# Expert routers: the router weights held and the tokens streamed through four column groups, and the copy of x moved into the choice of experts

## The chip, the cores and the metric

The kernel runs on one core of a Trainium2 chip, in one launch of about 4.6 ms. The time is the device time of an execution in microseconds. Its engines are TensorE (PE in the profile, its weight loads PEld), VectorE (DVE), ScalarE (ACT), GpSimd (POOL) and SyncE (SP), which here only issues DMAs. Each engine runs its own list of instructions in order; semaphores tie them together.

## The reference, cut to what matters

The reference is a stack of layers on 8192 tokens (8 x 1024) of 256 features. A mixture-of-experts layer comes twice: first of all, and again after the attention.

```python
def _L0_ffn_ref(x, Wr, br, W_up, b_up, W_down, b_down):
    n_tok, E = 8192, 8;  k = n_tok // E
    logits = xf @ Wr + br                       # xf: the normalized tokens, Wr: 256 x 8
    Sm = softmax(logits, axis=-1)
    G_t, idx_t = top_k(Sm.T, k)                 # each expert takes its 1024 best tokens
    mid = silu(tokens @ Wu + bu)                # tokens = xf[idx]
    out = mid @ W_down + b_down
    y = zeros_like(xf).at[idx].add(G[..., None] * out)
x = x + 0.5 * _L0_ffn_ref(_layernorm(x), ...)   # layer 1
x = x + _L0_attn_ref(_layernorm(x), ...)        # attention, 16 heads
x = x + 0.5 * _L0_ffn_ref(_layernorm(x), ...)   # layer 3, the same weights
# then channel mix, a state-space layer, channel mix
```

## The kernel before, in words

Each expert layer (moe, line 134) is three stages, one after the other, with a barrier between them: moe_router (m1r and m2r in the tile names), moe_choose (m1c, m2c) and moe_ffn (m1f, m2f).

**The router** works on batches b = 0 to 7 of 1024 tokens, held as 8 tiles (LT) of 128 tokens on the partitions and 256 features. For each batch SP loads x (1 MB) into one of five buffers (load), stores it unchanged to x_out (store; the experts' results are added to x_out later), and stores the normalized tokens to xn_dram, named table in the profile (store_normed, 1 MB). VectorE takes the statistics (stat, line 365), aggregates them (gathered, 373), POOL raises the variance to the power -1/2 (rstds, 281 and 285), VectorE normalizes (normed, 383). PE turns the normalized tiles (turn, 320: four blocks k of 4 transposes of 128x128), ACT copies each block out of PSUM to xT (264), features now on the partitions. PE multiplies for the logits (logits, 327): the 128 tokens of a tile are the weights, and the 8 columns of Wr move. In f32 each matmul is two instructions: 8 tiles x 2 halves of the features x 2 = 32 a batch. VectorE adds br and puts the sum into the tile logit (390).

PE's order is written out in USES: for each batch b the four blocks of transposes, then (second layer) the heads of batch b+2, then the logits. Each use takes the next of eight PSUM banks in turn, and waits until the use eight places before it is released (released): a block of transposes by ACT's copy, heads by VectorE's sum, logits by VectorE's add. VectorE's order for each b is normed(b+1), stat(b+2), gathered(b+2), logits(b).

In the second layer (front) the router also finishes the attention: PE multiplies the heads by w_out (heads, 312, four quarters k a batch), POOL adds the bias to x (biased, 275, 4.5 us, started right behind the power of the batch two before), VectorE adds the heads (summed, 354) ahead of the statistics, and this sum is what is stored to x_out. There the stores can't leave the stage.

**The choice** takes the softmax, regroups it through two DMAs from SP and two from ACT (regroup, 464), and finds each expert's threshold in 30 steps of VectorE and PE (545 to 555). Then it works out the slots of the chosen tokens (up to 600). SP also stores the gates beside the normalized tokens (471). The stage ends when all engines are at its barrier, SP behind its last store.

**The experts' stage** gathers the rows by those slots, multiplies, and adds the results to x_out by indirect DMAs.

Of the kernel before, what the change touches and what calls it, by code (L numbers as in the profile page):

```python
# [18 lines left out]
P = 128  # L19
# [114 lines left out]
def moe(nc, tag, x_in, x_out, xn_dram, Wr, br, Wup, bup, Wdown, bdown, consts, front=None):  # L134

    with ExitStack() as ctx:
        a = Pool_(nc, ctx, tag)
        logit = a.sb("logit", [P, TILES, E])
        slots = a.sb("slots", [P, E, 8], i32)

        fixed = [("ident", [P, P], fp32), ("same16", [P, P], fp32), ("below16", [P, P], fp32), ("pcol", [P, 1], fp32),
                 ("trow", [P, 512], bf16)]
        fixed = {n: a.sb(n, shape, dt) for n, shape, dt in fixed}
        moe_router(nc, tag + "r", x_in, x_out, xn_dram, Wr, br, consts, logit, fixed, front)
        moe_choose(nc, tag + "c", xn_dram, logit, slots, **fixed)
        moe_ffn(nc, tag + "f", x_out, xn_dram, Wup, bup, Wdown, bdown, consts, slots)


def moe_router(nc, tag, x_in, x_out, xn_dram, Wr, br, consts, logit, fixed, front):

    with ExitStack() as ctx:
        a = Pool_(nc, ctx, tag)
        NX, NO, NN, NPS = 5, 4, 3, 8
        ident = a.sb("ident", [P, P])
        wr = a.sb("wr", [P, DH, E])
        brb = a.sb("brb", [P, E])
        neg_half = a.sb("neg_half", [P, LT])  # L160
        xt = [None if front and u == 0 else a.sb(f"xt{u}", [P, LT, D]) for u in range(NX)]
# [9 lines left out]
        bn_ready, stats_ready, veps_ready, rstd_ready = (a.sem(n) for n in ("bn_ready", "stats_ready", "veps_ready", "rstd_ready"))  # L171
        xn_ready, t_ready, xT_ready = a.sem("xn_ready"), a.sem("t_ready"), a.sem("xT_ready")
        l_ready, logit_ready = a.sem("l_ready"), a.sem("logit_ready")
        fixed_loaded = a.sem("fixed_loaded")
        if front:

# [21 lines left out]
        with nc.Block() as block:  # L198
            @block.sync
            def _(sp):  # L200
                def load(b):
                    u = b % NX
                    if b >= NX:

                        sp.wait_ge(x_stored[u], 16 * (b // NX))
                        sp.wait_ge(xn_ready, LT * (b - NX + 1))
                    sp.dma_start(xt[u][:, :, :], rows(x_in, b)).then_inc(x_loaded[u], 16)

# [3 lines left out]
                    sp.dma_start(o[b % NO][:, :, :], oT.rearrange("b (h p) t -> b p h t", p=P)[b]).then_inc(o_loaded[b % NO], 16)  # L212

                def store(b):
                    if front:
                        sp.wait_ge(y_ready, 4 * (b + 1))
                    else:
                        sp.wait_ge(x_loaded[b % NX], x_loads(b))
                    sp.dma_start(rows(x_out, b), xt[b % NX][:, :, :]).then_inc(x_stored[b % NX], 16)

                def store_normed(b):
# [9 lines left out]
                if front:  # L231
                    for b in range(2, NO):
                        load_heads(b)
                store(0)
                store(1)
                store_normed(0)
                for b in range(B):
                    if front and b + NO < B:
                        load_heads(b + NO)
                    if b + 2 < B:  # L240
                        store(b + 2)
                    if b + 1 < B:
                        store_normed(b + 1)
                    if b + NX < B:
                        load(b + NX)
                for u in range(NX):
                    sp.wait_ge(x_stored[u], 16 * len(range(u, B, NX)))
                for u in range(NN):
                    sp.wait_ge(xn_stored[u], 16 * len(range(u, B, NN)))

            @block.scalar
            def _(act):
                act.dma_start(ident[:, :], consts["ident"]).then_inc(ident_loaded, 16)
                act.dma_start(wr[:, :, :], Wr.rearrange("(h p) e -> p h e", p=P)).then_inc(wr_loaded, 16)
                act.dma_start(brb[:, :], br.rearrange("(o e) -> o e", o=1).to_broadcast([P, E])).then_inc(wr_loaded, 16)
                for n, dst in fixed.items():
                    act.dma_start(dst[:, :], consts[n]).then_inc(fixed_loaded, 16)
                for b in range(B):
                    if b >= 2:
                        act.wait_ge(l_ready, b - 1)  # L260
                    for k in range(4):
                        h, q = k // 2, k % 2
                        act.wait_ge(t_ready, 4 * b + k + 1)
                        act.copy(xT[b % 2][:, h, q * BANK:(q + 1) * BANK], bank(b, "t", k)[:, :]).then_inc(xT_ready, 1)
                act.wait_ge(fixed_loaded, 16 * len(fixed))

            @block.gpsimd
            def _(pool):
                pool.memset(neg_half[:, :], -0.5).then_inc(fills_ready, 1)
                pool.wait_ge(fills_ready, 1)  # L270

                def biased(b):
                    if b:
# [22 lines left out]
            def _(pe):  # L296
# [25 lines left out]

                def logits(dst, b):
                    pe.wait_ge(xT_ready, 4 * (b + 1))
                    for t in range(LT):
                        for h in range(DH):
                            ins = pe.matmul(dst[:, t * E:(t + 1) * E], xT[b % 2][:, h, t * P:(t + 1) * P], wr[:, h, :],
                                            start=(h == 0), stop=(h == DH - 1))
                    ins.then_inc(l_ready, 1)

                if not front:
                    pe.wait_ge(ident_loaded, 16)
                for i, (b, kind, k) in enumerate(USES):
                    if i >= NPS:
                        released(*USES[i - NPS])
                    if kind == "o":
                        heads(ps[i % NPS], b, k)
                    elif kind == "t":
                        if front and b == 0 and k == 0:
                            pe.wait_ge(ident_loaded, 16)  # L340
                        turn(ps[i % NPS], b, k)
                    else:
                        if b == 0:
                            pe.wait_ge(wr_loaded, 32)
                        logits(ps[i % NPS], b)

            @block.vector
            def _(dve):
# [37 lines left out]
                def logits(b):  # L386
                    if b == 0:
                        dve.wait_ge(wr_loaded, 32)
                    dve.wait_ge(l_ready, b + 1)
                    dve.tensor_tensor(logit[:, b * LT:(b + 1) * LT, :],  # L390
                                      bank(b, "l", 0)[:, 0:LT * E].rearrange("p (t e) -> p t e", e=E),
                                      brb[:, :].rearrange("p (o e) -> p o e", o=1).to_broadcast([P, LT, E]),
                                      ALU.add).then_inc(logit_ready, 1)

                stat(0)
                gathered(0)
# [3 lines left out]
                for b in range(B):  # L400
                    if b + 1 < B:
                        normed(b + 1)
                    if b + 2 < B:
                        stat(b + 2)
                        gathered(b + 2)
                    logits(b)


def moe_choose(nc, tag, xn_dram, logit, slots, ident, same16, below16, pcol, trow):

    with ExitStack() as ctx:
# [40 lines left out]
        pos_ready, posT_ready = a.sem("pos_ready"), a.sem("posT_ready")  # L454
        hot_ready, rows_ready, idx_ps, idx_copied, out_ps = (a.sem(n) for n in ("hot_ready", "rows_ready", "idx_ps", "idx_copied", "out_ps"))
        lo_ready = a.sem("lo_ready")
        d_step = a.sem("d_step")
        STEPS = 30

        with nc.Block() as block:  # L460
# [6 lines left out]
            def _(sp):  # L467
                for h in (0, 2):
                    regroup(sp, h)
                sp.wait_ge(s_ready, 1)  # L470
                sp.dma_start(xn_dram.rearrange("(t p) r -> p t r", p=P)[:, :, D:ROW],
                             Srow[:, :, :]).then_inc(s_stored, 16)
                sp.wait_ge(s_stored, 16)

            @block.scalar
# [2482 lines left out]
```

## Time and profile before

| | us |
|---|---|
| median of 3 runs (4619.96 to 4630.18) | 4627.76 |
| the profiled execution | 4629.27 |
| its span | 4627.6 |
| first router (0 to 97.8), first choice (97.8 to 214.3) | 97.8, 116.5 |
| second router (1779.9 to 1909), second choice (1909 to 2025) | 129.1, 116.0 |

| stretch (us) | PE busy | DVE busy | ACT busy | POOL busy | granted clock | DMA share |
|---|---|---|---|---|---|---|
| 0 to 97.8 | 73.87 | 49.07 | 19.93 | 15.54 | 0.73 | 0.79 |
| 97.8 to 214.3 | 37.82 | 68.88 | 8.31 | 0.00 | 0.56 | 0.04 |
| 1779.9 to 1909 | 118.23 | 90.57 | 18.49 | 51.19 | 0.82 | 0.74 |
| 1909 to 2025 | 37.81 | 68.92 | 8.31 | 0.00 | 0.57 | 0.04 |

Over the whole span PE is busy 88%, VectorE 66%, ACT 50% and POOL 51%. These shares are means over stages with different limits. The granted clock is the share of full speed that TensorE was allowed: 1.00 is 2.4 GHz, 0.50 is 1.2 GHz, and a value between is a mean of the two over the stretch. Times in the timeline are microseconds from the start of the span; the bracket at the end of a row is the idle time of the engine ahead of it and who ended it.

### The profile page before, as it was taken

How to read it: one execution, taken by the hardware profiler on the slowest of the kernel's cores; microseconds unless marked ns; L12 is line 12 of the kernel's file. 1: busy time of each engine (PE TensorE's matmuls, PEld its weight loads, DVE VectorE, ACT ScalarE, POOL GpSimd, SP SyncE). 2: the span in 40 equal slices, each digit the busy share in tenths (PEclk: the TensorE clock that was granted, in tenths of full speed). 3: DMA queues.
4: the chain of work that ended last, by engine and by line, in shares of the span. 5: the costliest groups of instructions: out<-in, count | busy, mean ns of one | idle time of the engine just before them, and what ended most of it. 6: DMA issues, size and time to landing. Idle time of an engine off the chain costs nothing. (4 is left out here: it accounts for less than half of the span.)

```text
span 4627.6 us, 119245 instructions
## 1 busy us (share of the span) xinstructions
PE 4057.7 (88%) x49836; PEld 2624.0 (57%) x49836; DVE 3044.2 (66%) x5254; ACT 2325.7 (50%) x3856; POOL 2370.1 (51%) x1534
## 2 busy tenths in 40 slices
PE   6399878899999997659979799699999999997799
PEld 6266545233333335536647544388787778776577
DVE  5511154888888885631127477599899899997475
ACT  1022133477777773012226378667777776774233
POOL 1135443222222224114523255399999999998454
PEclk6599989899999998679989999899999999999899
DMA  7133276665655536333332466633433433332662
GB/s 226 44 89 53 40 233 227 96 94 94 94 95 94 95 64 223 93 99 52 51 76 73 139 242 245 214 89 99 100 91 95 105 100 93 95 100 78 250 229 82
DMA packets 339598, 549.41 MB, mean 119 GB/s; under 512 B 55488, under 2 KB 239200, under 8 KB 339040
## 3 DMA queue, kind: packets, MB, share of 16 engines
q1 hardware_dynamic: 285552, 467.46, 38.1%
q0 software_dynamic: 24576, 34.10, 4.5%
q10 hardware_dynamic: 28912, 40.02, 2.4%
q8 instruction: 398, 6.52, 0.6%
q14 instruction: 160, 1.31, 0.1%
HBM read 327.30 MB, written 212.32 MB: 117 GB/s over the span
## 5 line engine op out<-in xcount | busy, mean ns | idle before, releaser
L2501 POOL TENSOR_TENSOR s_hc<-s_hs,s_ct 128x1024 f32<-128x1024 f32 x512 | 1213.9, 2386 | 72.0 <-DVE s_hs L2480 56.2
L2480 DVE TENSOR_TENSOR_SCAN s_hs<-s_dA,s_psB 128x1024 f32<-128x1024 f32 x512 | 1167.5, 2285 | 106.2 <-PE s_psB L2404 36.8
L2404 PE MATMUL s_psB<-s_diag,s_duT 128*32 128x128 f32 x32768 | 967.9, 274 | 77.6 <-DVE s_hs L2480 41.5
L2404 PEld LDWEIGHTS s_psB<-s_diag,s_duT 128*32 128x32 f32 x32768 | 911.7, 110 | 183.8 <-issue 102.8
L1351 DVE CUSTOM_DVE_ANT_0 a_masked<-a_psM,k_later 128x1024 f32<-128x1024 f32 (+7 forms) x1024 | 724.8, 750 | 145.4 <-PE a_psM L1409 142.5
L2345 ACT ACTIVATE s_dA<-s_dlt,s_aneg 128x1024 f32<-128x1024 f32 x512 | 587.7, 1148 | 344.8 <-DVE s_hs L2480 339.7
L1333 ACT ACTIVATE a_wt<-a_psE 128x512 f32<-128x512 f32 (+1 forms) x1216 | 625.3, 579 | 266.8 <-PE a_psE L1435 256.9
L1312 POOL TENSOR_SCALAR_AFFINE_SELECT a_wt<-a_wt 128x512 f32<-128x512 f32 x256 | 162.4, 634 | 691.5 <-ACT a_wt L1333 691.5
L2325 ACT ACTIVATE s_diag<-s_ident,s_bt 128x128 f32<-128x128 f32 x956 | 317.5, 388 | 13.7 <-ACT s_ys L2334 13.7
L1409 PE MATMUL a_psM<-a_kst,a_qst 96*128 96x512 bf16 (+3 forms) x1152 | 306.1, 330 | 14.4 <-DVE a_mx L1351 10.6
L1435 PE MATMUL a_psE<-a_qst,a_kst 99*128 99x512 bf16 (+3 forms) x1152 | 308.1, 329 | 6.9 <-ACT a_wt L1333 6.6
L2417 PE MATMUL s_psY<-s_hc,s_gsum 128*32 128x512 f32 x2064 | 255.6, 602 | 5.9 <-POOL s_hc L2501 5.9
L1451 PE MATMUL a_psO<-a_wt,a_va 128*32 128x512 f32 (+3 forms) x2304 | 245.5, 498 | 0.4 <-POOL a_wt L1312 0.4
L1435 PEld LDWEIGHTS a_psE<-a_qst,a_kst 99*128 99x128 bf16 x1152 | 94.5, 97 | 248.9 <-ACT a_wt L1333 188.9
L2143 PE MATMUL s_ps<-s_hT,s_w_in 128*128 128x512 f32 x512 | 222.1, 594 | 1.3 <-ACT s_hT L1947 1.3
L698 POOL DMA_INDIRECT x<-m2f_y,m_slots x64 | 100.9, 1577 | 175.1 <-DVE m2f_y L754 160.5
L698 POOL DMA_INDIRECT x<-m1f_y,m_slots x64 | 100.8, 1574 | 175.1 <-DVE m1f_y L754 160.5
L718 ACT ACTIVATE m2f_mid<-m2f_psU,m2f_bu 128x512 f32<-128x512 f32 x80 | 55.0, 687 | 237.4 <-PE m2f_psU L787 236.6
L718 ACT ACTIVATE m1f_mid<-m1f_psU,m1f_bu 128x512 f32<-128x512 f32 x80 | 55.0, 687 | 236.4 <-PE m1f_psU L787 236.3
L1409 PEld LDWEIGHTS a_psM<-a_kst,a_qst 96*128 96x128 bf16 x1152 | 105.6, 98 | 112.5 <-DVE a_mx L1351 59.2
L2143 PEld LDWEIGHTS s_ps<-s_hT,s_w_in 128*128 128x128 f32 x512 | 96.5, 190 | 126.1 <-issue 116.7
L787 PE MATMUL m2f_psU<-m2f_gT,m2f_wup 128*128 128x512 f32 x320 | 142.9, 602 | 1.7 <-DVE m2f_gT L743 0.9
(358 smaller groups left out, 6352.8 us busy)
## 6 DMA issues: line engine op xcount, KB each, us to landing
s_dlt<-dd SPq DMA_DIRECT2D x128, 512.0 KB
a_qst<-qs SPq DMA_DIRECT2D x144, 128.0 KB
a_kst<-ks SPq DMA_DIRECT2D x144, 128.0 KB
yd<-s_ys ACTq DMA_DIRECT2D x33, 512.0 KB
vs<-a_va ACTq DMA_DIRECT2D x32, 512.0 KB, 3.6
zsd<-s_zs SPq DMA_DIRECT2D x32, 512.0 KB, 2.7
ucd<-s_uc SPq DMA_DIRECT2D x8, 2048.0 KB, 9.3
dd<-s_dl SPq DMA_DIRECT2D x32, 512.0 KB, 3.6
```

The lines of the kernel that those rows point to most:

```text
L1333: act.activation(wt[k % NW][:, x:x + c, 0:q1 - q0], psE[s % NE][:, 0:c * (q1 - q0)].rearrange("p (x q) -> p x q", x=c), ACT.Exp, scale=HD ...
L1351: dve.tensor_tensor_reduce(masked[u % 2][:, 0:w], psM[:, place[u]:place[u] + w], later[:, L - w:], 1.0, -3e38, ALU.add, ALU.max, mx[g % 2] ...
L1409: ins = pe.matmul(psM[:, place[u] + c:place[u] + c + r], qst[g % HG][0:SK, x, j * P:(j + 1) * P], kst[g % HG][0:SK, x, c:c + r], start=Tru ...
L1435: ins = pe.matmul(psE[s % NE][:, x * (q1 - q0):(x + 1) * (q1 - q0)], kst[g % HG][0:SK + PARTS, x0 + x, kt * P:(kt + 1) * P], qst[g % HG][0 ...
L1451: ins = pe.matmul(psO[AUG * x:AUG * (x + 1), q0 % BANK:q0 % BANK + q1 - q0], va[g % HG][:, kt, x, :], wt[k % NW][:, x, 0:q1 - q0], start=( ...
L2143: ins = pe.matmul(dst[:, c:c + BANK], w_in[:, h, e * P:(e + 1) * P], hT[b % 2][:, h, c:c + BANK], start=(h == 0), stop=(h == DH - 1))
L2325: ins = act.activation(diag[:, place(n, u), c, :], ident[:, :], ACT.Copy, scale=bt[u][:, c, n:n + 1])
L2345: act.activation(dA[k % 2][:, :], dlt[j % 2][:, q % NB, :], ACT.Exp, scale=aneg[:, k:k + 1]).then_inc(dA_ready, 1)
L2404: ins = pe.matmul(psB[s][DG * m:DG * (m + 1), c * P:(c + 1) * P], duT[j % 2][:, c, DG * r:DG * (r + 1)], diag[:, place(NB * g + m, u), c, ...
L2417: ins = pe.matmul(psY[DG * r:DG * (r + 1), c:c + BANK], gsum[:, :], hc[NB * (g % 2) + r][:, c:c + BANK], start=(g == 0), stop=(g == NQ - 1))
L2480: dve.tensor_tensor_scan(hs[k % 2][:, :], dA[k % 2][:, :], psB[s][:, :], 0.0, ALU.mult, ALU.add).then_inc(scanned, 1)
L2501: pool.tensor_tensor(hc[NB * (g % 2) + r][:, :], hs[k % 2][:, :], ct[:, g, :], ALU.mult).then_inc(weighed, 1)
```

## The change

Five things change, all in the expert layers.

1. The logits' operands change places: Wr is the weight (padded with zeros to QC = 32 columns), the turned tokens move, 256 columns at a time. The four quarters m of a batch's 1024 tokens go into four column groups of PE, so that quarter m's logits land on PSUM partitions 32m to 32m+31, experts on the partitions and tokens on the columns.
2. ACT copies these 128x256 values to a tile lg, and PE turns them back with two transposes (turn_logits), into a further part of the same PSUM bank. They stand behind the transposes of the next batch.
3. VectorE adds br in two operations of 128x32, a batch later than before and at another place: normed(b+1), logits(b-1), stat(b+2), gathered(b+2).
4. In the first layer the router stores no x_out. Instead SP copies x to x_out from DRAM to DRAM in the choice, eight transfers of 1 MB, after all four regroups have landed, and waits for them at the stage's end.
5. POOL fills the weights' tile with zeros, and ACT's load of Wr waits for that.

```diff
@@ moe
-        moe_choose(nc, tag + "c", xn_dram, logit, slots, **fixed)
+        moe_choose(nc, tag + "c", xn_dram, logit, slots, None if front else (x_out, x_in), **fixed)
@@ moe_router
+        QC = 32
-        wr = a.sb("wr", [P, DH, E])
+        wr = a.sb("wr", [P, DH, QC])
+        lg = a.sb("lg", [P, 2 * P])
@@ SP (store(0), store(1) and the wait for x_stored at the end likewise only in front)
-                        sp.wait_ge(x_stored[u], 16 * (b // NX))
+                        if front:
+                            sp.wait_ge(x_stored[u], 16 * (b // NX))
...
-                    if b + 2 < B:
+                    if front and b + 2 < B:
                         store(b + 2)
@@ ACT
+                act.wait_ge(fills_ready, 2)
+                act.dma_start(wr[:, :, 0:E], Wr.rearrange("(h p) e -> p h e", p=P)).then_inc(wr_loaded, 16)
...
+                    act.wait_ge(l_ready, b + 1)
+                    if b:
+                        act.wait_ge(turned_ready, b)
+                    act.copy(lg[:, :], bank(b, "l", 0)[:, 0:2 * P]).then_inc(lg_ready, 1)
@@ POOL
+                pool.memset(wr[:, :, :], 0.0).then_inc(fills_ready, 1)
                 pool.memset(neg_half[:, :], -0.5).then_inc(fills_ready, 1)
-                pool.wait_ge(fills_ready, 1)
+                pool.wait_ge(fills_ready, 2)
@@ PE
-                    for t in range(LT):
-                        for h in range(DH):
-                            ins = pe.matmul(dst[:, t * E:(t + 1) * E], xT[b % 2][:, h, t * P:(t + 1) * P], wr[:, h, :],
-                                            start=(h == 0), stop=(h == DH - 1))
+                    for h in range(DH):
+                        for m in range(4):
+                            ins = pe.matmul(dst[QC * m:QC * (m + 1), 0:2 * P], wr[:, h, :],
+                                            xT[b % 2][:, h, 2 * P * m:2 * P * (m + 1)], start=(h == 0), stop=(h == DH - 1))
...
+                def turn_logits(b):
+                    pe.wait_ge(lg_ready, b + 1)
+                    for c in range(2):
+                        ins = pe.transpose(bank(b, "l", 0)[:, (2 + c) * P:(3 + c) * P], lg[:, c * P:(c + 1) * P], ident[:, :])
+                    ins.then_inc(turned_ready, 1)
...
                         turn(ps[i % NPS], b, k)
+                        if b and k == 3:
+                            turn_logits(b - 1)
...
+                turn_logits(B - 1)
@@ VectorE
-                    dve.wait_ge(l_ready, b + 1)
-                    dve.tensor_tensor(logit[:, b * LT:(b + 1) * LT, :],
-                                      bank(b, "l", 0)[:, 0:LT * E].rearrange("p (t e) -> p t e", e=E),
-                                      brb[:, :].rearrange("p (o e) -> p o e", o=1).to_broadcast([P, LT, E]),
-                                      ALU.add).then_inc(logit_ready, 1)
+                    dve.wait_ge(turned_ready, b + 1)
+                    for c in range(2):
+                        ins = dve.tensor_tensor(logit[:, b * LT:(b + 1) * LT, :].rearrange("p (m c) e -> p c m e", c=2)[:, c],
+                                                bank(b, "l", 0)[:, (2 + c) * P:(3 + c) * P].rearrange("p (m e) -> p m e", e=QC)[:, :, 0:E],
+                                                brb[:, :].rearrange("p (o e) -> p o e", o=1).to_broadcast([P, 4, E]), ALU.add)
+                    ins.then_inc(logit_ready, 1)
...
                         normed(b + 1)
+                    if b:
+                        logits(b - 1)
                     if b + 2 < B:
                         stat(b + 2)
                         gathered(b + 2)
-                    logits(b)
+                logits(B - 1)
@@ moe_choose, SP
+                if passing:
+                    sp.wait_ge(v_loaded, 64)
+                    for b in range(B):
+                        sp.dma_start(rows(passing[0], b), rows(passing[1], b)).then_inc(passed_on, 16)
+                    sp.wait_ge(passed_on, 16 * B)
                 sp.wait_ge(s_stored, 16)
```

## Rows read from the trace of the kernel before

**Rows 1.** Timeline, first router: start us, us, engine line op tiles, [idle before].
```profile
47.81 3.65 PE L320 MATMUL m1r_ps<-m1r_ident,m1r_xn 128*128 128x128 f32 x16
...
51.50 0.58 ACT L264 COPY m1r_xT<-m1r_ps 128x512 f32<-128x512 f32 x1 [0.27 <-PE m1r_ps L320]
...
52.23 6.97 PE L327 MATMUL m1r_ps<-m1r_wr,m1r_xT 128*128 128x8 f32 x32 [0.77 <-ACT m1r_xT L264]
...
59.05 3.65 PE L320 MATMUL m1r_ps<-m1r_ident,m1r_xn 128*128 128x128 f32 x16
```

**Rows 2.** Grouped lines, logit matmuls: count | busy us, mean ns | idle.
```profile
L327 PE MATMUL m1r_ps<-m1r_wr,m1r_xT 128*128 128x8 f32 x256 | 45.8, 321 | 6.2 <-ACT m1r_xT L264 6.2
...
L327 PE MATMUL m2r_ps<-m2r_wr,m2r_xT 128*128 128x8 f32 x256 | 33.8, 272 | 1.5 <-ACT m2r_xT L264 1.5
```

**Rows 3.** Timeline of the first router's end: last normalization, last add.
```profile
79.44 2.67 DVE L383 TENSOR_SCALAR m1r_xn<-m1r_xt,m1r_mv,m1r_rstd 128x256 f32<-128x256 f32 x8
...
96.65 0.22 DVE L390 TENSOR_TENSOR m_logit<-m1r_ps,m1r_brb 128x64 f32<-128x64 f32 x1 [8.81 <-PE m1r_ps L327]
```

**Rows 4.** Timeline of the first router: VectorE and POOL, from normalization 1.
```profile
20.26 2.67 DVE L383 TENSOR_SCALAR m1r_xn<-m1r_xt,m1r_mv,m1r_rstd 128x256 f32<-128x256 f32 x8 [2.12 <-POOL m1r_rstd L285]
...
28.45 2.66 DVE L383 TENSOR_SCALAR m1r_xn<-m1r_xt,m1r_mv,m1r_rstd 128x256 f32<-128x256 f32 x8
...
31.03 2.70 DVE L365 BATCH_NORM_STATS2 m1r_stats<-m1r_xt 128x6 f32<-128x256 f32 x8
...
33.77 0.64 DVE L373 BATCH_NORM_AGGREGATE m1r_mv<-m1r_stats 128x2 f32<-128x6 f32 x8
...
34.82 1.67 POOL L285 TENSOR_TENSOR m1r_rstd<-m1r_veps,m1r_neg_half 128x8 f32<-128x8 f32 x1
```

**Rows 5.** Timeline of the second router: heads, a period of VectorE and POOL.
```profile
1807.21 7.07 PE L312 MATMUL m2r_ps<-k_w_o,m2r_o 128*128 128x256 f32 x32
...
1851.70 6.86 DVE L383 TENSOR_SCALAR m2r_xn<-m2r_xt,m2r_mv,m2r_rstd 128x256 f32<-128x256 f32 x8 [2.00 <-POOL m2r_rstd L285]
...
1858.49 2.47 DVE L354 TENSOR_TENSOR k_x<-k_x,m2r_ps 128x512 f32<-128x512 f32 x4
...
1864.30 0.19 DVE L390 TENSOR_TENSOR m_logit<-m2r_ps,m2r_brb 128x64 f32<-128x64 f32 x1
...
1864.79 1.66 POOL L285 TENSOR_TENSOR m2r_rstd<-m2r_veps,m2r_neg_half 128x8 f32<-128x8 f32 x1
```

**Rows 6.** Timeline of the second router's end.
```profile
1891.85 2.67 DVE L383 TENSOR_SCALAR m2r_xn<-m2r_xt,m2r_mv,m2r_rstd 128x256 f32<-128x256 f32 x8 [1.99 <-POOL m2r_rstd L285]
...
1907.94 0.22 DVE L390 TENSOR_TENSOR m_logit<-m2r_ps,m2r_brb 128x64 f32<-128x64 f32 x1 [11.02 <-PE m2r_ps L327]
```

**Rows 7.** Timeline of the scan: matmuls in four column groups.
```profile
2976.15 0.20 PEld L2458 LDWEIGHTS s_psY<-s_hc,s_gsum 128*32 128x32 f32 x8 [0.33 <-issue]
2976.15 2.69 PE L2458 MATMUL s_psY<-s_hc,s_gsum 128*32 128x512 f32 x16
...
3394.83 1.90 PE L2417 MATMUL s_psY<-s_hc,s_gsum 128*32 128x512 f32 x16
```

**Rows 8.** Timeline of the scan: an ACT copy of 128x128.
```profile
2974.42 0.27 ACT L2368 COPY s_bt<-s_psB 128x128 f32<-128x128 f32 x1 [0.82 <-PE s_psB L2392]
```

**Rows 9.** Windows, first router: busy (count) by engine, clock, DMA share, GB/s.
```profile
50.00:60.00 10.00, 9.23 (x44) 8.86 (x43) 4.88 (x22) 1.55 (x3) 1.91 (x2) 0.50 1.09 364
```

**Rows 10.** Timeline of the first choice: first and last step on VectorE.
```profile
107.60 0.75 DVE L545 TENSOR_SCALAR_CACHE_REDUCE m1c_junk<-m1c_V,m1c_cand 128x512 f32<-128x512 f32 x1 [2.44 <-DMA m1c_V<-m1c_SvT]
...
212.86 0.47 DVE L600 SCALAR_TENSOR_TENSOR m_slots<-m1c_psO,m1c_idf 64x64 int32<-64x64 f32 x2
```

**Rows 11.** DMA issues, first choice, gate store: KB each, us to landing.
```profile
table<-m1c_Srow SPq DMA_DIRECT2D x1, 256.0 KB, 8.0
```

**Rows 12.** Windows of the second router, PE idle behind heads.
```profile
1798.00:1800.00 2.00, 0.00 (x0) 0.00 (x0) 1.97 (x6) 0.00 (x0) 2.00 (x1) 1.00 1.07 388
1800.00:1802.00 2.00, 0.00 (x0) 0.00 (x0) 2.00 (x5) 0.00 (x0) 2.00 (x1) 0.54 1.03 412
```

More of the change, by code:

```diff
@@ L173, in moe_router @@
         l_ready, logit_ready = a.sem("l_ready"), a.sem("logit_ready")
+        lg_ready, turned_ready = a.sem("lg_ready"), a.sem("turned_ready")
         fixed_loaded = a.sem("fixed_loaded")
@@ L214, in store @@
                 def store(b):
[L215 to L218, printed above, removed]
+                    sp.wait_ge(y_ready, 4 * (b + 1))
                     sp.dma_start(rows(x_out, b), xt[b % NX][:, :, :]).then_inc(x_stored[b % NX], 16)
@@ L233, in _ @@
                         load_heads(b)
-                store(0)
-                store(1)
+                if front:
+                    store(0)
+                    store(1)
                 store_normed(0)
@@ L245, in _ @@
                         load(b + NX)
-                for u in range(NX):
-                    sp.wait_ge(x_stored[u], 16 * len(range(u, B, NX)))
+                if front:
+                    for u in range(NX):
+                        sp.wait_ge(x_stored[u], 16 * len(range(u, B, NX)))
                 for u in range(NN):
@@ L253, in _ @@
                 act.dma_start(ident[:, :], consts["ident"]).then_inc(ident_loaded, 16)
-                act.dma_start(wr[:, :, :], Wr.rearrange("(h p) e -> p h e", p=P)).then_inc(wr_loaded, 16)
+                act.wait_ge(fills_ready, 2)
+                act.dma_start(wr[:, :, 0:E], Wr.rearrange("(h p) e -> p h e", p=P)).then_inc(wr_loaded, 16)
                 act.dma_start(brb[:, :], br.rearrange("(o e) -> o e", o=1).to_broadcast([P, E])).then_inc(wr_loaded, 16)
@@ L405, in _, with moe_choose @@
                         gathered(b + 2)
-                    logits(b)
-def moe_choose(nc, tag, xn_dram, logit, slots, ident, same16, below16, pcol, trow):
+                logits(B - 1)
+def moe_choose(nc, tag, xn_dram, logit, slots, passing, ident, same16, below16, pcol, trow):
     with ExitStack() as ctx:
@@ L456, in moe_choose @@
         lo_ready = a.sem("lo_ready")
-        d_step = a.sem("d_step")
+        d_step, passed_on = a.sem("d_step"), a.sem("passed_on")
         STEPS = 30
```

## The prediction

> **What bounds the kernel now.** I read the page's part 2 (the 40 slices) first: the two routers lie in slice 1 and around slice 16, where the DMA share is high and the granted clock low, unlike the long attention and scan stages. The chain of waits does not help here, since it can be followed back only a few per cent; so each router is read from its own stretch of the timeline, and what the edits cost from the grouped lines.
>
> The first router runs to 96.87 us and is a loop through PE and ACT. A period at the low clock is: 16 transposes 3.65 us, the wait for the last ACT copy of xT (which ends at 52.08), then 32 logit matmuls in 6.97 us, then the next transposes [rows 1]. That is 11.24 us from one block of transposes (47.81) to the next (59.05); VectorE's normalization of two batches on stands behind the logits (its add waits for them). The logit matmuls alone are 45.8 us in the first router and 33.8 in the second [rows 2]. They load 128x128 tokens as weights to stream 8 columns. The end of this stage is the last add at 96.65, 14.76 us after the last normalization (79.44 + 2.67) is done [rows 3].
>
> Under that loop lies another, of VectorE and POOL: normalize 2.66, statistics, aggregate, then POOL's power ends at 36.49 and the next normalization could start 0.04 later: 36.53 - 28.45 = 8.08 us without any add [rows 4]. This is what the first router falls to.
>
> The second router is already on that second loop: normalization 6.86 us (POOL adds the bias at that time), sums of the heads 2.47, statistics, aggregate, the 0.19 us add, POOL's power to 1866.45 and 0.04 more, i.e. 14.78 us from 1851.70 to 1866.48 [rows 5]. The add sits in the time in which VectorE waits for POOL: free today. PE has little to do with this period; it matters in the tail, where the add ends 13.64 us after the last normalization (1894.52 to 1908.16) [rows 6].
>
> **The change part by part, first router.**
>
> (a) 32 matmuls with 8 columns become 16 instructions (2 halves of the tokens' features, 4 column groups, 2 passes for f32) with 256 columns and 32 weight columns. The nearest row is the scan's s_psY: 16 instructions of the same form in four column groups, 512 columns, in 1.90 us at the full clock, and 2.69 us in one that starts at the low one [rows 7]. Half the columns: 0.95 us; at the low clock at most twice that. I take 1.4, instead of 6.97. PE then needs about 3.65 + 0.85 + 1.4 + 0.5 = 6.4 us of a period, less than 8.08, so PE is no longer the bound.
>
> (b) One ACT copy of 128x256 is added, between 0.27 (128x128) [rows 8] and 0.58 (128x512) [rows 1]: 0.43. ACT has four copies of 0.58 a batch: hidden, except at the end. Two transposes are added, 2/16 of 3.65 = 0.46, with the fill of an isolated pair an estimated 0.5 to 0.9: I take 0.7, hidden too except at the end.
>
> (c) One add of 0.22 us becomes two of half the size, and they move from behind the aggregate, where VectorE waits for POOL, to between normalization and statistics, where nothing covers them. Bounds: 0.11 to 0.22 each. I take 0.2 each, as small operations here are mostly fixed cost, so +0.4: a period of 8.48. In exchange the add no longer waits for this batch's logits but for those of one before, which are long done.
>
> So: normalization 1 starts at 20.26 as now [rows 4] (the loads ahead of it are the same), number 2 at 28.34, then five periods of 8.48: number 7 starts at 70.7 and ends at 73.4. Tail at the low clock: 12 transposes 2.74, copy 0.27 + 0.58, wake-up 0.15, logits 1.4, copy 0.1 + 0.43, two transposes 0.7, two adds 0.05 + 0.4: 6.9 us (bounds 5.9 to 8.5, from the prices above). The stage ends at 80.3 instead of 96.87: **16.6 us off** (15 to 17.6).
>
> The Trainium skill speaks against (a): TensorEngine Tiling, Key Properties, says that a change of tiling mode drains TensorE, and each batch now changes twice. In this trace the weight loads of the s_psY form that follow a full-width form stand idle for 0.33 us [rows 7]; by that rule four changes in the two tails would take up to 1.3 us of the gain, and the sum above goes without it.
>
> (d) The stores of x_out (8 MB of the 24 MB that the stage moves) leave the stage. Its DMA engines are saturated, from 50 to 60 us still with a share of 1.09 at 364 GB/s [rows 9], so this takes away what would bind next: load and normalized store alone are 2.1 MB a period, 247 GB/s. The last normalized store (1 MB, 2.9 us at 364 GB/s) lies within the 6.9 us tail.
>
> (e) The copy from x to x_out, DRAM to DRAM, is issued by SP in the choice behind its two regroup loads and the store of the gates, after all four regroups have landed, so nothing of the choice queues behind it. The choice is VectorE and PE alone from 107.60 to 213.3 [rows 10]: 105.7 us. No such copy is in the trace. The same 1 KB pieces move at 364 GB/s between DRAM and SBUF: 8.39 MB in 23 us. The slow end is the gate store, 256 KB in 32-byte pieces in 8.0 us, 33 GB/s [rows 11]: 254 us, 149 too long. I take half of 364 (each byte read and written in DRAM), 46 us, as pieces of 1 KB are the near row: hidden, cost 0. It stays free above 79 GB/s.
>
> (f) The zero fill of wr on POOL and the router weights' load waiting for it: some 0.1 us, ahead of a load that only the first logits need. 0.
>
> **Second router.** Its stores stay, and no copy is added. PE gains as much, but VectorE's loop is what ends the period. The two adds leave the covered place: +0.4 for five batches (batches 3 to 7). And there is a new wait: in the ring of eight PSUM banks the fourth quarter of the heads of batch b+3 takes the bank of the logits of batch b. Their add now comes after normalization b+2, directly ahead of the sums of b+3. So these eight matmuls can't be ready early: 7.07 / 4 = 1.77 us at the full clock [rows 5] and some 0.3 of signals, against three sums of 0.62 that VectorE has meanwhile: stall s = 0.2. At the low clock 3.5 us: s = 2.0. PE is idle a few us ahead of it. In an idle stretch behind heads the clock still showed 1.00 from 1798 to 1800 us and was on its way to 0.50 in the next 2 us [rows 12]; which level the fourth quarter meets is open, and I take near the middle, s = 0.9. So 5 x (0.4 + 0.9) = +6.5 on VectorE's loop, and the tail becomes 6.9 instead of 13.64, -6.7: **-0.2**, with ends of -3.7 (s = 0.2) and +5.3 (s = 2.0).
>
> **Sum.** -16.6 - 0.2 = -16.8 us. The profiled execution took 4629.27 us (span 4627.6): 4612.5. It lies 1.5 above the median of the runs, 4627.76, so I forecast 4611.
>
> **The rivals.**
>
> 1. *The fourth quarter always starts cold.* Everything as above, but s = 2.0 in all five batches of the second router: -16.6 + 5.3 = -11.3, 4616.5. For it: after PE's idling the clock falls to 0.50 [rows 12]. Against: PE would then be slower, so its idle time shorter. The Trainium skill has this as a rule: TensorE: Matmul & The Clock Gate, HAM oscillation, says that idling between bursts takes the clock back each time, so that every burst starts cold; the trace so far shows both levels.
>
> 2. *The copy does not fit (slower).* Its place is the end of the choice, where SP waits for it and all engines for SP. At 60 GB/s it takes 140 us from 91, ends at 231 instead of 196.7: +34, in all 4645. It costs something below 79 GB/s and outweighs the gain below 68. For it: no DRAM-to-DRAM row, and 33 GB/s for small pieces. Against: pieces of 1 KB move at 364.
>
> 3. *The column groups don't overlap (the change doesn't do what it says).* Then 16 x 0.221 = 3.5 us at the full clock, 7.1 at the low: PE 3.65 + 0.85 + 7.1 + 0.5 = 12.1 a period against 11.24 now, +7 in the first router with its longer tail and about +5 in the second, where PE becomes the bound: 4640. Against: 1.90 us for 16 [rows 7].
>
> **How the numbers follow.** Forecast 0.74, rival 1 0.16, rival 2 0.05, rival 3 0.04; 0.01 is left. Range: -20.8 and the run-to-run spread below (4602), rival 1 and some us above (4622). Within 0.2% (9.3 us) this kernel can't be told from no change: faster means below 4618.5. That holds for nearly all of the forecast (0.72) and two thirds of rival 1 (0.10): 0.82; the rest of both is no change: 0.10; rivals 2 and 3: slower, 0.08.
>
> **What would show it.** Right: in the first router normalizations 8.5 us apart, the choice starting near 81 us, PE with idle time ahead of each block of transposes, the choice itself unchanged in length and the copy over before 140 us. In the second: sums of the heads with a gap before the fourth, the adds between normalization and statistics, and a stage of about the same length. Wrong: normalizations still 11 us apart (PE still bound), a gap between the last slots and the gathers (the copy), or a second router longer by over 6 us.

## The result and the profile after

| | us |
|---|---|
| kernel before, median of 20 runs (4619.96 to 4637.34) | 4627.49 |
| changed kernel, median of 20 runs (4612.11 to 4626.51) | 4618.92 |
| ratio, with its 95% interval | 0.9977 (0.9971 to 0.9984) |
| the same in us: ratio less 1, times 4627.5 | -10.6 (-13.4 to -7.4) |
| profiled execution of the changed kernel, its span | 4618.48, 4616.8 |

The change makes the kernel faster, by some six tenths of the 16.8 us of the forecast (the two medians alone differ by 8.6, half of it). It is a close result: the prediction called a time below 4618.5 faster, and the median lies 0.4 above that; only the interval, from 20 runs against 20, excludes no change. Stages of the two profiled executions, in us (a stage ends where the next one's first instruction starts; the projection stands between the first layer's experts and the attention; the scan is taken from the first to the last instruction that starts on its tile s_hs):

| | before | after |
|---|---|---|
| first router | 97.8 | 79.4 |
| first choice, up to the experts' first operation | 130.4 | 130.0 |
| projection | 214.7 | 219.5 |
| attention | 966.2 | 968.7 |
| second router | 129.2 | 132.3 |
| scan | 1272.9 | 1268.3 |

**First router.** Its timeline after the change: start, us, engine, line, operation, tiles, and in the bracket the idle time ahead and who ended it.

```profile
45.04 2.67 DVE L404 TENSOR_SCALAR m1r_xn<-m1r_xt,m1r_mv,m1r_rstd 128x256 f32<-128x256 f32 x8 [2.12 <-POOL m1r_rstd L297]
47.63 0.28 DVE L413 TENSOR_TENSOR m_logit<-m1r_ps,m1r_brb 128x32 f32<-128x32 f32 x2
47.83 2.70 DVE L386 BATCH_NORM_STATS2 m1r_stats<-m1r_xt 128x6 f32<-128x256 f32 x8
50.56 0.64 DVE L394 BATCH_NORM_AGGREGATE m1r_mv<-m1r_stats 128x2 f32<-128x6 f32 x8
51.41 1.47 PE L339 MATMUL m1r_ps<-m1r_xT,m1r_wr 128*32 128x256 f32 x16 [0.34 <-ACT m1r_xT L271]
51.61 1.67 POOL L297 TENSOR_TENSOR m1r_rstd<-m1r_veps,m1r_neg_half 128x8 f32<-128x8 f32 x1
53.32 2.67 DVE L404 TENSOR_SCALAR m1r_xn<-m1r_xt,m1r_mv,m1r_rstd 128x256 f32<-128x256 f32 x8 [2.12 <-POOL m1r_rstd L297]
...
69.88 2.67 DVE L404 TENSOR_SCALAR m1r_xn<-m1r_xt,m1r_mv,m1r_rstd 128x256 f32<-128x256 f32 x8 [2.12 <-POOL m1r_rstd L297]
...
76.21 1.07 PE L339 MATMUL m1r_ps<-m1r_xT,m1r_wr 128*32 128x256 f32 x16 [0.34 <-ACT m1r_xT L271]
77.33 0.37 ACT L275 COPY m1r_lg<-m1r_ps 128x256 f32<-128x256 f32 x1 [1.27 <-PE m1r_ps L339]
77.76 0.44 PE L346 MATMUL m1r_ps<-m1r_ident,m1r_lg 128*128 128x128 f32 x2 [0.48 <-ACT m1r_lg L275]
78.24 0.29 DVE L413 TENSOR_TENSOR m_logit<-m1r_ps,m1r_brb 128x32 f32<-128x32 f32 x2 [2.04 <-PE m1r_ps L346]
79.44 0.69 DVE L560 TENSOR_REDUCE m1c_mx<-m_logit 128x64 f32<-128x512 f32 x1 [0.91 <-PEq L74]
```

Normalizations now follow each other at 53.32 - 45.04 = 8.28 us, and each waits for POOL, no longer for PE: the loop of VectorE and POOL [rows 4] binds, where it was PE and ACT [rows 1]. The adds lengthen it by 0.2 (8.08 without them). Logits of one batch take 1.47 us here and 1.07 at the end; before, the eight batches took 4.09 to 6.97. From the last normalization's end (69.88 + 2.67 = 72.55) to the last add's (78.53) it is 5.98 us; before, 14.76 [rows 3].

**Second router.** The same view:

```profile
1828.89 6.85 DVE L404 TENSOR_SCALAR m2r_xn<-m2r_xt,m2r_mv,m2r_rstd 128x256 f32<-128x256 f32 x8 [2.10 <-POOL m2r_rstd L297]
1835.66 0.28 DVE L413 TENSOR_TENSOR m_logit<-m2r_ps,m2r_brb 128x32 f32<-128x32 f32 x2
1835.86 1.87 DVE L375 TENSOR_TENSOR m2r_xt<-m2r_xt,m2r_ps 128x512 f32<-128x512 f32 x3
1836.00 3.78 PE L324 MATMUL m2r_ps<-k_w_o,k_o 128*128 128x256 f32 x8 [4.48 <-DVE m_logit L413]
1839.82 0.69 DVE L375 TENSOR_TENSOR m2r_xt<-m2r_xt,m2r_ps 128x512 f32<-128x512 f32 x1 [2.08 <-PE m2r_ps L324]
...
1846.04 6.85 DVE L404 TENSOR_SCALAR m2r_xn<-m2r_xt,m2r_mv,m2r_rstd 128x256 f32<-128x256 f32 x8 [2.12 <-POOL m2r_rstd L297]
...
1883.24 1.99 PE L324 MATMUL m2r_ps<-k_w_o,m2r_o 128*128 128x256 f32 x8 [0.41 <-DVE m_logit L413]
1885.27 0.69 DVE L375 TENSOR_TENSOR m2r_xt<-m2r_xt,m2r_ps 128x512 f32<-128x512 f32 x1 [0.30 <-PE m2r_ps L324]
1891.48 2.67 DVE L404 TENSOR_SCALAR m2r_xn<-m2r_xt,m2r_mv,m2r_rstd 128x256 f32<-128x256 f32 x8 [2.11 <-POOL m2r_rstd L297]
...
1900.38 0.29 DVE L413 TENSOR_TENSOR m_logit<-m2r_ps,m2r_brb 128x32 f32<-128x32 f32 x2 [2.53 <-PE m2r_ps L346]
```

The period is 1846.04 - 1828.89 = 17.15 us, against 14.78 before [rows 5]. Read the fourth quarter of the heads at 1836.00: PE has idled 4.48 us, the add releases it, its eight matmuls take 3.78 us (granted clock 0.50 from 1836 to 1839.8), and VectorE's fourth sum waits 2.08 us for them. Four batches look so (idle 4.48 to 6.70, stalls of 2.08 to 2.09). In the last one the normalization ahead is a short one (2.67 us, with no bias add of POOL's beside it), PE idles only 0.41 us, the quarter takes 1.99 (clock 1.00) and the stall is 0.30. The tail is 1900.67 - (1891.48 + 2.67) = 6.5 us, 13.64 before [rows 6]. The same stalls, four of 2.08 to 2.09 and one of 0.30, stand in the profiles of e2_second and e5_stores below.

Windows of the second router ahead of such a quarter, and of the first choice (us, busy and count of PE, PEld, DVE, ACT, POOL, then granted clock, DMA share, GB/s):

```profile
1814.00:1816.00 2.00, 0.00 (x0) 0.00 (x0) 2.00 (x1) 0.00 (x0) 2.00 (x1) 1.00 1.07 369
1816.00:1818.00 2.00, 0.00 (x0) 0.00 (x0) 2.00 (x7) 0.00 (x0) 0.20 (x1) 0.74 1.10 389
1818.00:1820.00 2.00, 1.14 (x3) 0.96 (x4) 2.00 (x7) 0.00 (x0) 0.00 (x0) 0.50 0.76 303
1820.00:1822.00 2.00, 2.00 (x6) 1.57 (x5) 0.60 (x1) 0.00 (x0) 0.00 (x0) 0.50 0.00 0
...
100.00:110.00 10.00, 2.93 (x10) 2.51 (x10) 6.17 (x23) 0.00 (x0) 0.00 (x0) 0.50 1.01 306
110.00:120.00 10.00, 3.52 (x12) 3.01 (x12) 5.58 (x22) 0.00 (x0) 0.00 (x0) 0.50 1.03 326
120.00:130.00 10.00, 2.93 (x10) 2.50 (x10) 6.19 (x23) 0.00 (x0) 0.00 (x0) 0.50 0.04 12
```

PE has been idle since 1812.16 us, the clock falls from 1.00 (2.4 GHz) to 0.50 (1.2 GHz) within the next two rows, and the quarter that starts in the third row runs at the low level. In the choice the copy moves 306 to 326 GB/s and is over by about 120 us, 90 us ahead of the choice's end.

### The profile page after: what moved, and what is told of

Its sections match the earlier page's. It is cut to its first block and busy times, and to the rows that moved or that the text cites. A ratio compares the mean times of both kernels' runs of the same rounds, so it can differ in the third digit from the quotient of the medians.

```text
span 4616.8 us, 118840 instructions
## 1 busy us (share of the span) xinstructions
PE 4004.6 (87%) x49612; PEld 2548.5 (55%) x49612; DVE 3047.8 (66%) x5270; ACT 2330.9 (50%) x3872; POOL 2372.3 (51%) x1536
## 5 line engine op out<-in xcount | busy, mean ns | idle before, releaser
L2356 ACT ACTIVATE s_diag<-s_ident,s_bt 128x128 f32<-128x128 f32 x956 | 317.5, 388 | 13.4 <-ACT s_ys L2365 13.4
L1440 PE MATMUL a_psM<-a_kst,a_qst 96*128 96x512 bf16 (+3 forms) x1152 | 306.0, 330 | 14.4 <-DVE a_mx L1382 10.6
L2174 PEld LDWEIGHTS s_ps<-s_hT,s_w_in 128*128 128x128 f32 x512 | 96.5, 190 | 126.1 <-issue 116.7
```

The lines of the kernel that those rows point to most:

```text
L1440: ins = pe.matmul(psM[:, place[u] + c:place[u] + c + r], qst[g % HG][0:SK, x, j * P:(j + 1) * P], kst[g % HG][0:SK, x, c:c + r], start=Tru ...
L2174: ins = pe.matmul(dst[:, c:c + BANK], w_in[:, h, e * P:(e + 1) * P], hT[b % 2][:, h, c:c + BANK], start=(h == 0), stop=(h == DH - 1))
L2356: ins = act.activation(diag[:, place(n, u), c, :], ident[:, :], ACT.Copy, scale=bt[u][:, c, n:n + 1])
```

## The experiments

All times are against the kernel before in runs beside it (the difference is again taken from the ratio, not from the medians); the last column holds stages of the one profiled execution of each.

| run | median us | us against before | of its profile |
|---|---|---|---|
| e1_first | 4612.81 | -15.3 (-21.8 to -8.8) | first router 80.3, second (old) 129.1 |
| e2_second | 4636.89 | +6.0 (0 to +12.5) | first router (old) 100.3, second 131.9 |
| e3_gap | 4607.11 | -22.2 (-30.1 to -14.4) | second router 122.1 |
| e4_warm | 4612.22 | -18.5 (-27.3 to -10.2) | second router 127.8 |
| e5_stores | 4618.76 | -10.2 (-15.7 to -4.2) | first router 79.6 |
| e6_gap_both | 4607.57 | -21.3 (-28.7 to -14.4) | first router 78.7, second 121.6 |
| e7_before | 4622.55, one run | the same kernel | first router 89.1, second 131.8 |
| e9_copy | 4633.59 | +4.2 (-0.9 to +9.3) | first router (old) 95.5, second (old) 126.1 |

**Which layer carries the gain.** e1_first has the change in the first layer only, e2_second in the second only.

```diff
-        moe_router(nc, tag + "r", ...)
+        (moe_router_old if front else moe_router)(nc, tag + "r", ...)      # e1_first
+        (moe_router if front else moe_router_old)(nc, tag + "r", ...)      # e2_second
-        moe_choose(nc, tag + "c", xn_dram, logit, slots, None if front else (x_out, x_in), **fixed)
+        moe_choose(nc, tag + "c", xn_dram, logit, slots, None, **fixed)    # e2_second
```

> The change in the first layer alone; the second layer's router is that of before. Theory A (the first router gives its gain in full, the second takes some back, what lies between is untouched): the first choice starts at 79.4 us instead of 97.8, the second router lasts 129 us as before, and the kernel takes some 18.3 us less than before, 4609, also less than the changed kernel by about 3. Rival B (part of the 18.3 us is lost in the stages behind, in the projection or the attention, as the one profile of the changed kernel shows 7 us longer there): 4614 to 4617, with these stages 5 to 7 us longer again.

> The change in the second layer alone; the first layer's router and its stores are those of before, and nothing is copied in the choice. Theory A: the second router takes 132.3 us instead of 129.2 from its first matmul to the choice, so the kernel is 3 us slower than before, 4630.5, which a measurement can hardly tell from no change. Rival B: a loss behind the first router does not show here, so the kernel is the same 3 us slower, and the projection and the attention have the lengths of before (201 and 958 us).

Measured: -15.3 and +6.0 us. The first layer's half alone is worth what the forecast gave it; the second layer's half costs something, or at best nothing. Their sum, -9.3, is the whole change's -10.6 within the intervals. The median of e1_first, 4612.81, lies between its theory A (4609) and its rival B (4614 to 4617), and its profile has something of both: the projection is 5 us longer (219.7), the attention is not (966.1). More on that below, under the projection.

**What the stall in the second router is.** e3_gap puts the second layer's adds back behind the aggregate, where VectorE waits for POOL.

```diff
                     if b + 1 < B:
                         normed(b + 1)
-                    if b:
+                    if b and not front:
                         logits(b - 1)
                     if b + 2 < B:
                         stat(b + 2)
                         gathered(b + 2)
-                logits(B - 1)
+                    if front or b == B - 1:
+                        logits(b)
```

> The changed kernel with one thing undone in the second router: VectorE's adds of the logits of batch b stand behind the aggregate of batch b+2, in the time in which VectorE waits for POOL, and not ahead of the sums of the next heads. Theory A (the bank ring: the fourth quarter of the heads waits for that add, 2.09 us a batch, and the adds themselves are uncovered, 0.27 us): the gap ahead of the fourth sum is gone, the period falls from 17.1 to 14.8 us, and with the short tail the second router takes some 122.5 us: 10 us less than the changed kernel, 4609. Rival B (the period grew because PE is cold and late anyway, with the bank as no cause): the gap stays, and the kernel takes 4617 to 4619.

Measured: -22.2 us, and the second router 122.1 instead of 132.3, as theory A had it. Its timeline:

```profile
1819.40 6.87 DVE L404 TENSOR_SCALAR m2r_xn<-m2r_xt,m2r_mv,m2r_rstd 128x256 f32<-128x256 f32 x8 [1.93 <-POOL m2r_rstd L297]
1826.19 2.46 DVE L375 TENSOR_TENSOR m2r_xt<-m2r_xt,m2r_ps 128x512 f32<-128x512 f32 x4
...
1832.00 0.25 DVE L413 TENSOR_TENSOR m_logit<-m2r_ps,m2r_brb 128x32 f32<-128x32 f32 x2
...
1834.19 6.86 DVE L404 TENSOR_SCALAR m2r_xn<-m2r_xt,m2r_mv,m2r_rstd 128x256 f32<-128x256 f32 x8 [1.95 <-POOL m2r_rstd L297]
```

The four sums stand in one row without a gap (2.46 us), the add lies at 1832.00 in front of the wait for POOL, and the period is 14.79 us, that of before [rows 5]. The bank that a fourth quarter needs is now free a whole normalization ahead of the sums. So the loss in the second router is the place of the add and nothing in the new matmuls: what remains of the change there is the shorter tail, some 129 less 122 = 7 us.

e4_warm leaves the adds where the change has them and keeps PE busy ahead of the fourth quarter: the third quarter's product is computed three times over in batches 3 to 7.

```diff
-                    for j in range(2):
+                    for again in range(3 if k == 2 and b >= 3 else 1):
+                        for j in range(2):
```

> The changed kernel with more work for PE in its idle time: the third quarter of the heads is multiplied three times over from batch 3 on (the same values into the same bank), 3.5 us of matmuls at the full clock that end before the fourth quarter may start. Theory A (of the 2.09 us stall 1.8 are the low clock that PE falls to while it idles for 4.5 us): the fourth quarter takes 1.99 us instead of 3.78 in all five batches, the stall falls to 0.3 us, and the second router gets 7 us shorter, 4612. Rival B (the clock is not the cause, or falls all the same): the quarter still takes 3.78 us, and the kernel takes 4619 or, as the added work delays PE, more.

Measured: -18.5 us, second router 127.8: 4.5 off, not the 7 of theory A. That the median, 4612.22, is the 4612 of theory A all the same is luck. Timeline, then windows with the columns as above:

```profile
1818.74 3.41 PE L325 MATMUL m2r_ps<-k_w_o,m2r_o 128*128 128x256 f32 x8 [2.58 <-DVE m_logit L414]
1822.19 0.69 DVE L376 TENSOR_TENSOR m2r_xt<-m2r_xt,m2r_ps 128x512 f32<-128x512 f32 x1 [1.71 <-PE m2r_ps L325]
...
1835.51 1.99 PE L325 MATMUL m2r_ps<-k_w_o,k_o 128*128 128x256 f32 x8 [1.61 <-DVE m_logit L414]
1837.54 0.69 DVE L376 TENSOR_TENSOR m2r_xt<-m2r_xt,m2r_ps 128x512 f32<-128x512 f32 x1 [0.30 <-PE m2r_ps L325]
...
1880.01 0.69 DVE L376 TENSOR_TENSOR m2r_xt<-m2r_xt,m2r_ps 128x512 f32<-128x512 f32 x1 [1.47 <-PE m2r_ps L325]
```

```profile
1818.00:1822.00 4.00, 3.26 (x8) 2.47 (x8) 2.48 (x7) 0.00 (x0) 0.00 (x0) 0.57 0.34 136
1834.00:1838.00 4.00, 2.50 (x20) 1.84 (x24) 3.70 (x10) 0.00 (x0) 0.00 (x0) 1.00 0.57 224
```

At 1835.51 the same eight matmuls, released by the same add, take 1.99 us at a clock of 1.00 and the stall is 0.30; at 1818.74, in the one batch in which PE still idled 2.58 us and the clock was at 0.57, they take 3.41 and the stall is 1.71. The quarter at 1835.51 is batch 4's; those of batches 5 and 6 take 1.99 with a stall of 0.30 too. In the last batch the added work makes PE itself late, with stalls of 1.47 (1880.01) and 1.04. So the stall's size is the clock of the quarter; that is shown for three batches of five, and the expectation overlooked that the added work has a price of its own.

e6_gap_both puts the adds behind the aggregate in both routers:

```diff
-                    if b:
-                        logits(b - 1)
                     if b + 2 < B:
                         stat(b + 2)
                         gathered(b + 2)
-                logits(B - 1)
+                    logits(b)
```

> The changed kernel with VectorE's adds behind the aggregate, in the time of waiting for POOL, in both routers. Theory A (the adds are then covered in the first router too, where they cost 0.2 us a period uncovered): the second router as in the run with the second layer's adds moved, 122 us, the first 1.2 us shorter, its choice starting at 78.2, its period 8.08; in all 4606. Rival B (in the first router an add behind the aggregate has to wait for PE's turned logits, which come only some 4 us after a normalization): the period gets longer than 8.28 and the choice starts after 80.

```profile
44.89 2.67 DVE L404 TENSOR_SCALAR m1r_xn<-m1r_xt,m1r_mv,m1r_rstd 128x256 f32<-128x256 f32 x8 [1.94 <-POOL m1r_rstd L297]
...
52.97 2.67 DVE L404 TENSOR_SCALAR m1r_xn<-m1r_xt,m1r_mv,m1r_rstd 128x256 f32<-128x256 f32 x8 [1.94 <-POOL m1r_rstd L297]
```

The first router's period is 52.97 - 44.89 = 8.08 us, what the loop was read to be without any add [rows 4]; the choice starts at 78.7 us, where 78.2 was expected. The time, 4607.57 (-21.3), can't be told from that of e3_gap. These two are the fastest versions that were run.

**What the stores and the copy are worth.** e5_stores is the changed kernel with x_out stored in the first router as before, and no copy; e9_copy has the old logits, no stores and the copy.

```diff
 e5_stores, against the changed kernel (cut)
-        moe_choose(nc, tag + "c", xn_dram, logit, slots, None if front else (x_out, x_in), **fixed)
+        moe_choose(nc, tag + "c", xn_dram, logit, slots, None, **fixed)
...
-                    if front and b + 2 < B:
+                    if b + 2 < B:
                         store(b + 2)
 e9_copy, against the kernel before (cut)
-        moe_choose(nc, tag + "c", xn_dram, logit, slots, **fixed)
+        moe_choose(nc, tag + "c", xn_dram, logit, slots, None if front else (x_out, x_in), **fixed)
...
-                    if b + 2 < B:
+                    if front and b + 2 < B:
                         store(b + 2)
```

> The changed kernel with one part undone: the first router stores x_out itself, as before, and nothing is copied in the choice. Theory A (taking the stores out was needed: with them the stage moves 25.2 MB, 69 us at 364 GB/s, beside a period of 8.28 us that would ask for 380 GB/s): loads or stores come late, and the first choice starts 2 to 8 us later than 79.4. Rival B (the new logits alone give the gain, the stores were hidden and still are): it starts at 79 to 80, and the kernel takes as long as the changed one, 4619. In both the choice keeps its length, 130 us to the first matmul of the experts.

> One part of the change alone: the first router doesn't store x_out, the copy stands in the choice, and the logits are computed as before. Theory A (the stage is a loop through PE and ACT, its DMA engines are full but late for nobody): the periods stay at 8.4 to 11.2 us, the choice starts at 96 to 100, and the kernel takes as long as before. Rival B (the full DMA engines held the stage up): the choice starts 3 us or more earlier than in the kernel before. In both the copy is over by about 31 us after its first issue, and the choice as long as before, 130 us to the experts' first matmul.

Measured: -10.2 and +4.2 us. Windows and the choice's first step in e5_stores:

```profile
40.00:50.00 10.00, 7.04 (x43) 5.78 (x43) 7.86 (x32) 3.30 (x6) 1.90 (x2) 0.67 1.08 363
```

```profile
79.64 0.69 DVE L561 TENSOR_REDUCE m1c_mx<-m_logit 128x64 f32<-128x512 f32 x1 [0.91 <-PEq L74]
```

The DMA engines are full (1.08, 363 GB/s), yet the choice starts at 79.64 us, 0.2 behind the changed kernel: nobody waits for these transfers. Theory A, which was the forecast's part (d), falls. In e9_copy the choice started at 95.5, its copy took 24.81 us of issuing, and the choice's length stayed (129.8). The 95.5 lie just outside theory A's 96 to 100 and short of rival B's 3 us, and within what the old first router takes by itself (89.1 to 100.3, next experiment), so this start settles nothing; the time does: it shows no gain (-0.9 to +9.3). Stores and copy are worth nothing that these runs can measure; the gain comes from the logits.

**How firm the base is.** e7_before is the kernel before, profiled once more.

> The kernel before, unchanged, for a second profile of the stages that the change doesn't touch. Theory A (these stages vary between executions by some us, whatever the routers are): the projection of the second layer takes 215 to 220 us and not 214.7 again, or the scan another length than 1272.9, by 2 us or more. Rival B (they are fixed, and the 4 to 5 us that the projection takes longer in the changed kernel belong to the change): 214 to 215.5 and 1272 to 1274.

In this run the two stages that were asked about came out as rival B has them: projection 214.8 us, scan 1272.4. The other profiles go against it, though. The projection follows below; the scan, whose code is the same in all ten profiles, took 1268.3 to 1278.3 us, both ends of it with the changed first router, so the 4.6 us by which it is shorter in the first table can't be put down to the change. The stage that did differ is the first router.

Grouped lines (count, busy us, mean ns, idle ahead) of e7_before, then of e9_copy, whose first router has the same logits:

```profile
L327 PE MATMUL m1r_ps<-m1r_wr,m1r_xT 128*128 128x8 f32 x256 | 37.9, 289 | 6.1 <-ACT m1r_xT L264 6.1
```

```profile
L330 PE MATMUL m1r_ps<-m1r_wr,m1r_xT 128*128 128x8 f32 x256 | 43.7, 312 | 6.2 <-ACT m1r_xT L267 6.2
```

The same 256 matmuls took 37.9 us here and 45.8 in the execution that the forecast was read from [rows 2], and the first router was 89.1 us long instead of 97.8. The eight batches of 32 differ: here one took 6.97 us, there four. Three of those four have a granted clock of 0.50 throughout (such as 52.2 to 59.2 us), the faster ones 0.69 to 0.89; the one at 21.23 us stands in a window of 1.00, so that near the start the recorded clock does not go with the durations. In four profiles (e7_before, e9_copy, before, e2_second) the old first router ended at 89.1, 95.5, 97.8 and 100.3, 95.7 in the mean, in step with the busy time of this row (37.9, 43.7, 45.8, 47.8) and with the batches that took 6.97 (1, 3, 4, 5). The new one, no longer bound by PE, ended between 79.4 and 80.3 in the four that have it unaltered.

**The projection.** It has 214.7 us in the profile of before and 219.5 in that of after, though no instruction of it is changed. First windows of the changed kernel around the projection's start, then of e3_gap, whose code is the same up to there.

```profile
577.00:581.00 4.00, 3.41 (x16) 2.58 (x14) 2.73 (x15) 2.32 (x4) 1.06 (x2) 0.50 1.10 348
581.00:585.00 4.00, 3.92 (x5) 1.76 (x6) 2.67 (x8) 0.13 (x2) 0.85 (x1) 0.53 0.15 45
```

```profile
577.00:581.00 4.00, 3.49 (x16) 2.66 (x14) 2.81 (x15) 2.23 (x4) 0.99 (x2) 0.51 1.10 348
581.00:585.00 4.00, 3.84 (x9) 1.82 (x10) 3.04 (x9) 0.80 (x3) 0.92 (x1) 1.00 0.16 50
```

Both begin the projection at the same time, 581.1 and 581.2 us. In one the clock stays at 0.50 through nearly all of the next four us (5 matmuls), in the other it is at 1.00 (9 matmuls). The kernels' code is the same and their times are within 0.1 us up to there, so the change alone does not decide when the clock rises. Of the ten profiles five had it late at the start (after, e1_first, e4_warm, e5_stores and e9_copy: 219.5 to 219.8), e2_second once in the middle (218.8), and before, e7_before, e3_gap and e6_gap_both nowhere (214.7 to 215.6). With the old first router that is two of four, with the new one four of six: it can't be told from chance, and what decides it stays open. It does enter a comparison of two single profiles: 4.8 us of what the first router gained in them is given back here.

## Why the prediction was right or wrong

**First router, (a) to (c): right in its mechanism, and the loop that it falls to was named.** Period 8.28 us for 8.48, logits 1.07 to 1.93 for 1.4, copy 0.37 for 0.43, turn 0.44 for 0.7, adds 0.2 on the loop for 0.4; tail 5.98 for 6.9. The choice starts at 79.4 for about 81. All but the logits were taken a little too high, and the 1.4 for these lies between the two ends that were measured.

**The base was one execution.** The -16.6 us starts at that execution's 96.87. Against the mean of the four profiles with the old logits the stage gains 95.7 - 79.8 = 15.9 us; in single pairs it is 9 to 21. Against such a base e1_first's -15.3 us is the stage's gain in full. The old tail of the second router varies as well: 11.3 to 16.5 us in four profiles, 13.64 in the one that was read; the new one takes 6.4 to 6.8 in three.

**Second router: the step that failed is its stall, s = 0.9.** The new wait was found with its bank, its place and its two ends (s = 0.2 and 2.0), but which end holds was left open and s was taken near the middle. Measured: 2.08 to 2.09 in four batches and 0.30 in one. The five periods take 79.70 us (1811.78 to 1891.48) for 69.71 before (1822.14 to 1891.85), so 10.0 more on VectorE's loop for the forecast's 6.5, and the tail is 6.5 for 6.9: 10.0 - 7.1 = +2.9. Over the profiles the stage takes 132.1 (three with the new order, 131.9 to 132.3) less 129.05 (four with the old, 126.1 to 131.8) = +3.0, for the forecast's -0.2. The clock has two levels, and no batch of the changed kernel has a stall between the two ends (in e4_warm one has, 1.71, where the clock over the quarter was 0.57). PE's idle time ahead of the quarter (4.48 us and more against 0.41) says which end it is, and the rows held a hint: PE has to wait out a normalization, which takes 6.86 us beside POOL's bias add [rows 5] and 2.67 without it [rows 6]. Rival 1 has the mechanism of four batches of the five. The Trainium skill, TensorE: Matmul & The Clock Gate, HAM oscillation, has the rule, told of waits for DMA, that a long enough wait between bursts makes the next burst start cold; the trace agrees where PE idled 4.48 us (3.78 us for eight matmuls) and in most of the burst after 2.58 us (3.41), and the bursts after 0.41 and 1.61 us of idling were not cold (1.99 us).

**The sum.** -15.9 + 3.0 = -12.9 us by the means of the stages; measured -10.6, with -13.4 to -7.4. The 2.3 us between the two are within the interval. The 4618.92 us lie 7.9 above the forecast's 4611 and 2.4 above rival 1's 4616.5. They are within the forecast's range because that range was drawn to take in rival 1: the time was nearer to the rival, and so was the mechanism in the second router.

**(d) was wrong, and cost nothing.** Full DMA engines were called what would bind next; e5_stores keeps them full, and the router ends 0.2 us later.

**(e) was right that the copy hides, with 0.7 of the estimated time:** it was over 31 us after its first issue (89 to about 120), not 46. Rival 2 is excluded by the choice's unchanged length (130.4, 130.0), rival 3 by 16 instructions in 1.07 us.

**The rule on tiling modes.** TensorE's weight loads at the two changes of form, in the changed kernel's timeline:

```profile
1803.79 0.59 PEld L339 LDWEIGHTS m2r_ps<-m2r_xT,m2r_wr 128*32 128x32 f32 x16 [0.33 <-issue]
...
1804.79 1.73 PEld L332 LDWEIGHTS m2r_ps<-m2r_ident,m2r_xn 128*128 128x128 f32 x16 [0.41 <-issue]
```

They idle 0.33 and 0.41 us, as behind a full-width form in the scan [rows 7], which is in line with the drain that the Trainium skill, TensorEngine Tiling (Array Packing), Key Properties, speaks of. The 1.3 us worked out by that rule can't be seen: both tails are shorter than the sum without it (5.98 and 6.5 for 6.9), and in the first one the weight loads behind the two changes wait for ACT in any case (0.71 us at 76.18, 0.96 at 77.76).

## What to carry to other kernels

An instruction that is moved can take along the release of a buffer: look up who needs that buffer next, and at which clock this one will run after the idling that the new wait itself brings. Take such a cost at one of its two levels and decide by the idle time ahead; don't take a mean. Where a stage's length follows how fast PE ran, read it from two executions or more before a gain is counted from it, and put small operations into the time in which their engine waits anyway (e6_gap_both: the second router 121.6 us instead of 132.3, the first 78.7 instead of 79.4).

## What the runs showed of the hardware

The copy from DRAM to DRAM in the changed kernel, SP's timeline (start, us):

```profile
89.07 24.05 SPq L502 DMA_DIRECT2D x<-w_x  x8
```

At 306 to 326 GB/s in its middle it is near the 364 GB/s of the transfers between DRAM and SBUF [rows 9]; the halving that was assumed, as each byte is read and written in DRAM, is not there (over its whole 31 us the 8.39 MB make 271 GB/s, for the 182 assumed). DMA engines with a share of 1.08 to 1.10 from 10 to 70 us delayed nobody in e5_stores: there, as in the changed kernel, VectorE waits for a transfer at the first two loads only. And eight matmuls of one form took 1.99 or 3.78 us within one stage of one execution, by the clock that they met.
